# Moving the low-half subtractions of the feed-forward stage from VectorE to GpSimd, and one silu to the head of its unit

### What does this kernel compute?

```python
x = _layernorm(x + attn(x, ...))           # first sublayer
x = _layernorm(x + xattn(x, ctx, mask))    # second sublayer

# third sublayer: hidden_states is x, (4, 512, 512)
de = down_embed[indices]                   # (n, 8, 512), indices: 8 picks of 1024 for each token
ue = up_embed[indices]
ew = jnp.einsum('nh,nkh->nk', x, de)
ew = jax.nn.silu(ew) * jax.nn.softmax(scores, axis=-1)
experts_states = jnp.einsum('nk,nkh->nh', ew, ue).reshape(b, s, h)
mlp = jax.nn.silu(x @ gate_w) * (x @ up_w) @ down_w      # 512 -> 2048 -> 512
x = _layernorm(x + mlp.reshape(b, s, h) + experts_states)
```

### What was edited?

In the loop over units 8 to 31, `low_h` of both chunks and `low_w` (when the unit has one) are issued by GpSimd, between the row fetches of the slots 0 and 1 and those of slot 2, and no longer by VectorE, whose copies of the two helpers go. GpSimd already had helpers of the same names for units 0 to 7. GpSimd's `low_w` has no wait on `wlo_done`. On ScalarE the silu of chunk 0 of a unit moves from before the slot 2 `experts` of the unit ahead to after it.

```diff
@@ gpsimd
                 for n in range(BODY, UNITS):
                     follow(n, 0)
                     follow(n, 1)
+                    low_h(n, 0)
+                    low_h(n, 1)
+                    if n % TB and n // TB + 1 < NG:
+                        m = load_index(n // TB + 1, n % TB - 1)
+                        low_w(m, (n // TB + 1) % 2, n % TB - 1, m % 2)
                     if n > UNITS - TB:
                         final_power(n - (UNITS - TB) - 1)
                     follow(n, 2)
@@ scalar
-                silu(BODY, 0)
                 for n in range(BODY, UNITS):
+                    silu(n, 0)
                     experts(n, 0)
                     silu(n, 1)
                     experts(n, 1)
@@
-                    if n + 1 < UNITS:
-                        silu(n + 1, 0)
                     experts(n, 2)
@@ vector
-                def low_h(n, c):
-                    dve.wait_ge(hhi_done, GC * n + c + 1)
-                    hi, lo = h_of(n)
-                    nc.vector.tensor_tensor(lo[:, c], mid[c][:], hi[:, c].bitcast(F32), ALU.subtract).then_inc(hlo_done, 1)
-
-                def low_w(m, g_set, r, slot):
-                    dve.wait_ge(whi_done, m + 1)
-                    dve.wait_ge(wlo_done, m)
-                    hi, lo = parts(g_set, r)
-                    nc.vector.tensor_tensor(flat(lo, r), stage_of(r, slot), flat(hi, r).bitcast(F32), ALU.subtract).then_inc(wlo_done, 1)
@@
                     experts(n, 1)
-                    if n == UNITS - 1:
-                        for c in range(GC):
-                            low_h(n, c)
                     dve.wait_ge(acc_done, TB * (n - 1))
@@
                         final_variance(n - (UNITS - TB) - 1)
-                    if n < UNITS - 1:
-                        for c in range(GC):
-                            low_h(n, c)
-                    if n % TB and n // TB + 1 < NG:
-                        m = load_index(n // TB + 1, n % TB - 1)
-                        low_w(m, (n // TB + 1) % 2, n % TB - 1, m % 2)
                     dve.wait_ge(acc_done, TB * n)
                     experts(n, 2)
```

### Where does the old version spend its time?

How to read it: one execution, slowest core, us unless ns; L and a number is a source line. 1 busy time by engine, 2 the same in 40 slices (tenths; PEclk the granted TensorE clock), 3 DMA queues, 4 the chain that set the end, 5 groups by cost and what they waited for, 6 DMA issues and landing times.

```text
span 792.0 us, 10730 instructions
## 1 busy us (share of the span) xinstructions
PE 776.2 (98%) x3614; PEld 639.5 (81%) x3614; DVE 640.9 (81%) x1393; ACT 324.7 (41%) x704; POOL 259.1 (33%) x242
## 2 busy tenths in 40 slices
PE   8999999999899999999999999999999999999996
PEld 6888888888667778888888888888888888888885
DVE  6888679898889871476789888888888899889886
ACT  6444337366574422223443433434333343333224
POOL 1331222233122411014454433434343434444001
PEclk9999999999999999999999999999999999999998
DMA  8667504634454529001123322322432323332013
GB/s 320 238 143 177 107 0 120 172 82 82 76 144 115 151 86 295 1 1 32 53 72 89 95 78 77 96 80 59 115 111 75 94 85 111 107 83 63 1 76 136
DMA packets 51046, 81.16 MB, mean 102 GB/s; under 512 B 17487, under 2 KB 26447, under 8 KB 50480
## 3 DMA queue, kind: packets, MB, share of 16 engines
q0 software_dynamic: 24240, 32.96, 19.7%
q1 hardware_dynamic: 25168, 47.52, 17.4%
q10 hardware_dynamic: 1584, 0.01, 0.1%
HBM read 110.44 MB, written 12.58 MB: 155 GB/s over the span
## 4 chain that ended last, share of the span: by engine, by line
PE 64%; DVE 3%; POOL 2%; issue 2%; DMA 1%; ACT 1%; POOLq 0%; DVEq 0%; ACTq 0%
PE gu L1869 14%; PE gu L1870 14%; PE gu L1871 14%; PE ob L1943 6%; PE ob L1942 6%; PE ob L1947 6%; DMA xall<-in_mask_Bx1xS_ff 1%; DVE scratch L1544 0%; PE gu L2041 0%; PE ob L1896 0%; ACT junk L1430 0%; PE ob L1963 0%; DVE xall L1585 0%; DVE xall L1554 0%; POOL h_lo L1302 0%
## 5 line engine op out<-in xcount | busy, mean ns | idle before, releaser
L1869 PE MATMUL gu<-x_hi,w_hi 128*128 128x512 f32 x516 | 201.4, 390 | 0.0
L1871 PE MATMUL gu<-x_hi,w_lo 128*128 128x512 f32 x516 | 200.8, 389 | 0.0
L1870 PE MATMUL gu<-x_lo,w_hi 128*128 128x512 f32 x516 | 200.7, 389 | 0.0
L1871 PEld LDWEIGHTS gu<-x_hi,w_lo 128*128 128x128 f32 x516 | 96.9, 188 | 20.2
L1869 PEld LDWEIGHTS gu<-x_hi,w_hi 128*128 128x128 f32 x516 | 96.9, 188 | 20.0
L1870 PEld LDWEIGHTS gu<-x_lo,w_hi 128*128 128x128 f32 x516 | 96.9, 188 | 19.9
L1321 POOL DMA_INDIRECT ctx_q<-table_dram,row_i x64 | 75.2, 1175 | 107.6 <-DVE xall L1713 83.9
L1613 DVE TENSOR_TENSOR mid<-gu,mid 128x512 f32<-128x512 f32 x64 | 44.1, 689 | 80.7 <-PE gu L1871 75.2
L1321 POOL DMA_INDIRECT scratch<-table_dram,row_i x64 | 75.5, 1179 | 81.3 <-DVE xall L1713 65.5
L1452 ACT ACTIVATE gates<-dots 128x1 f32<-128x1 f32 x144 | 29.2, 203 | 154.1 <-DVE dots L1704 154.1
L1942 PE MATMUL ob<-w_hi,h_hi 128*128 128x512 f32 x224 | 87.1, 389 | 0.0
(11 more groups left out here) (260 smaller groups left out, 1445.3 us busy)
## 6 DMA issues: line engine op xcount, KB each, us to landing
stage<-in_ctx SPq DMA_DIRECT2D x7, 1024.0 KB, 5.9
total<-prod POOLq DMA_DIRECT2D x11, 512.0 KB, 4.7
xall<-half_bo POOLq DMA_DIRECT2D x4, 1024.0 KB, 10.0
xhat<-in_L_ffn_gate_w SPq DMA_DIRECT2D x8, 512.0 KB, 3.5
xhat<-in_L_ffn_up_w SPq DMA_DIRECT2D x8, 512.0 KB, 3.5
xall<-in_mask_Bx1xS_ff POOLq DMA_DIRECT2D x4, 1024.0 KB, 10.7
xhat<-in_L_ffn_down_w SPq DMA_DIRECT2D x8, 512.0 KB, 3.6
x_dram<-xall SPq DMA_DIRECT2D x4, 1024.0 KB, 6.9
```

Source lines behind the costliest of these rows:

```text
L1869: nc.tensor.matmul(dst, lhs[0], rhs[0], start=start, stop=False)
L1870: nc.tensor.matmul(dst, lhs[0], rhs[1], start=False, stop=False)
L1871: return nc.tensor.matmul(dst, lhs[1], rhs[0], start=False, stop=stop)
```

### What were the times without the change?

| | before |
|---|---|
| median of 3 runs | 794.07 us |
| the profiled execution's own time | 793.78 us |
| its span in the trace | 792.0 us |
| PE busy | 776.2 us (98%) |
| DVE busy | 640.9 us (81%) |
| ACT busy | 324.7 us (41%) |
| POOL busy | 259.1 us (33%) |

### What was expected?

The prediction took TensorE, which never waits in the changed stage, to bound the kernel. Its sum was 794.1 + 0, the moves costing nothing; it predicted 794.0 us, range 792.8 to 795.8.

### Faster or slower?

New time over old: 1.006, so slower.

The changed kernel takes 799.04 us (median of 6 runs, 798.86 to 799.27) against 793.92 us for the kernel before, run beside it on the same chip (6 runs, 793.47 to 795.26). The ratio is 1.006, with a 95% interval of 1.0048 to 1.0074: 5.1 us slower. The profiled execution of the changed kernel took 799.09 us, with a span of 797.2 us.

A forecast was written before the change was run, and what follows sets the result against it.

The forecast's parts named there:

- what bounds the stage: Units 8 to 31: TensorE, busy 100.00 of 100 us, sets the time; work taken off VectorE cannot shorten it.
- the prices on GpSimd: Low halves of h and weights cost GpSimd 1356 and 2388 ns each, leaving it near 70% busy.
- the relief of VectorE: 46 low halves of h and 15 of weights leave VectorE, 48.1 us, none on TensorE's path.
- the silu as harmless: ScalarE's silu of the next unit, behind the last expert dots: VectorE's multiply behind it is needed a whole unit later.
- The other side: GpSimd's subtractions delay row fetches, so VectorE's dots: 0.3 us in 22 expert units, 800.7 us; chance of slower 0.14.
- the last unit: Tightest place: GpSimd's low half of h ready near 776.8 us, TensorE reads it first at 780.10, 3.3 us to spare.

### Why was the prediction wrong?

**The cause.** The change moves 48.1 us of subtractions from VectorE to GpSimd, and VectorE's expert dots, which read two fp32 tiles from SBUF, then wait when GpSimd is subtracting: the dots grow from 98.4 to 166.1 us, 67.7 us more. The same change puts the silu of chunk 0 behind the last dots of the unit before it. Together they make VectorE's chain longer than TensorE's unit of 16.32 us. VectorE's lag (the start of its multiply for a unit's second chunk, behind the moment when TensorE has made that chunk's products) was 0.3 us in most units before the change and grows to 9.7 us by unit 19; in seven of the units from there on TensorE waits, 5.1 us in all, six times for that silu. It takes both: with the silu put back and the subtractions left on GpSimd the kernel took 794.1 us, with the silu moved alone 793.81 us, with both 799.04 us, and the kernel before 793.9 us.

**Right: what bounds the stage.** The prediction said that TensorE sets the time in units 8 to 31 (busy 100.00 of 100 us) and that relief for VectorE can't shorten it. No kernel of this study was measurably faster, not even the one that gave VectorE all the relief and no contention (793.76 us, ratio 0.9994, interval 0.9981 to 1.0006).

**Right: the prices on GpSimd.** It took 1356 ns and 2388 ns for the two subtractions and a load of about 70% from the trace; measured were 1307 ns, 2421 ns and 66 to 70 us of 100.

**Wrong: the relief of VectorE.** The prediction put the cost of the moves at 0, as it took VectorE's other work to cost what it had cost, so that VectorE would have 48.1 us more to spare. This is the step that failed: the dots took 67.7 us more, and VectorE's busy time per 100 us rose from 88.53 to 94.24. That GpSimd's subtractions do it was shown by writing instead: with fills of the same tiles, longer than the subtractions and with the silu moved, dots stayed at 685 ns and the kernel took 793.76 us. With GpSimd subtracting tiles that nobody needs, and VectorE not relieved, the kernel took 828.48 us in its one run, some 8 us of it (an estimate) by a TensorE clock that fell to half at long waits of TensorE. The Trainium skill, in SBUF — State Buffer, section Who interferes with whom, states just this: "A DVE instruction with two SBUF inputs contends with a GpSimd instruction that reads SBUF, not with one that only writes it". The traces agree on each half: one group of dots took 1257 ns in the mean beside subtractions and 685 ns beside fills. The Trainium skill, in SBUF — State Buffer, section Summary: rules for kernel authors, says that of two such instructions the second one to issue is blocked until the first finishes. Here a dot that began 0.43 us into three subtractions on end took 5.03 us and ended 0.55 us after the last: it waited for the run, not for one instruction. Where GpSimd left 0.14 us between two subtractions, with the tiles that nobody needs, VectorE did get in after the first.

**Wrong: the silu as harmless.** The prediction said that it is needed only a whole unit later. That holds while VectorE keeps up: alone, the move made VectorE wait for the silu for 13.6 us, and it still waited 27.0 us for TensorE. It fails when VectorE has nothing to spare, and the slack was not a whole unit: TensorE waited for the silu from a lag of 9.6 us on, not 16.32. Each unit then pays some 0.4 us of ScalarE between a dot and the multiply, and the silu also frees the gate bank that TensorE needs, so VectorE's lateness reaches TensorE through it. With the silu in its old place VectorE was busy for 96.75 of 100 us and lagged by 5.0 us at most, and TensorE never waited.

**The other side, with another mechanism.** The prediction's way to a slower kernel was GpSimd's order: row fetches behind subtractions, rows late at the dots, 800.7 us. That this size is near is luck, as the mechanism is another: in the changed kernel VectorE stood idle for 0.8 us in all before its 144 dots, so the rows were there, and with fills in place of the subtractions, in the same order, TensorE never waited. Order has one part in it: the seventh wait of TensorE, 0.81 us, was for a low half that stood behind row fetches. The case of a VectorE delayed by GpSimd in place of relieved had no price in the sum, and so the range ended at 795.8 us.

**Right: the last unit.** TensorE was expected to find its low half in time there, and it did; the last wait is at 747.07 us, and the period behind it is 16.32 us again. The margin was mis-sized: 3.3 us were forecast, but VectorE was still 2.6 us late there, the low half ended at 784.24 us and TensorE read it first at 785.29, 1.05 us later.

### What carries over to other kernels?

Before moving elementwise work from VectorE to GpSimd, list what VectorE will run beside it. Here instructions with two SBUF inputs waited for GpSimd's subtractions, until the end of the run where these followed each other without a gap, and additions with one of two inputs in PSUM didn't. So set the moved work beside the latter, or count the run's length as a cost of VectorE. One SBUF input is no safe sign: a copy waited for 4.5 us, while statistics did not wait. A busy share that rises after work was taken away is the sign, and the longest single instruction in the timeline shows it where a group's mean does not. Slack that is enough for each of two changes can be too little for both: price them on the same engine's chain, and follow the lag from unit to unit, since the loss begins only when it is used up (here after eleven units).

### What did the runs show of the hardware that was not expected?

- A two-input dot of VectorE beside three subtractions on end of GpSimd took 5.03 us in place of 0.68; it was not let in between two of them. All dots but one that met subtractions for more than 0.05 us ended 0.55 to 0.56 us after the last of the run; the one, at 422.23 us, got in after the first of three, and the next two took 1.74 and 2.84 us in place of 1.31 and 2.42. A dot that is shown to begin 0.50 us before the run waited for its end as well (3.60 us, for two subtractions).
- GpSimd's fills (527 ns for 128x512, 955 ns for 128x1024) delay no dot: 76 overlapped ones took 52.2 us, 686 ns each. They do delay the small copies of row numbers: with fills in place of the subtractions, the 8 copies beside fills took 0.44 us each, the other 7 0.16 us.
- GpSimd's row fetches (1.0 to 1.5 us each) delay no dot either: 81 dots that overlap them and no subtraction in the changed kernel take 0.68 us each.
- The small copies of row numbers on VectorE, one SBUF input each, went from 217 to 472 ns in the mean, by one alone: it met a run of GpSimd's subtractions, took 4.50 us and ended 0.04 us after the run. Of the normalisations of 128x512 with one tile as input, two waited in the same way (1.52 us in place of 0.54); four statistics of 128x512 beside subtractions kept 0.69 us.
